# The first expert stage of a four-layer vision tower: another routing front, another combine, and wide products ahead of ten sums

## The chip, the cores and the metric

The kernel runs on one core of one Trainium2 chip. The metric is the device time of one execution in microseconds; lower is better. Engines: TensorE (PE, its weight loads PEld), VectorE (DVE), ScalarE (ACT), GpSimd (POOL) and SyncE (SP, which here only issues DMAs).

## The reference

The tower has four layers of attention and feed-forward on 16 images of 65 positions, so 1040 tokens of 128 features. The change is in the feed-forward of layer 0, a two-level mixture of experts: 2 of 4 groups for each token, in each group 2 of 8 experts, and a layer norm for each group.

```
gw = _topk_gate(x @ wg_group, GK, G)
z = _layernorm(x, ln_g, ln_b)
out = jnp.zeros_like(x)
for g in range(G):
    iw = _topk_gate(z @ wg_inner[g], EK, E)
    moe = jnp.zeros_like(z)
    for e in range(E):
        h = jax.nn.relu(z @ W1[g, e] + b1[g, e])
        moe = moe + iw[:, e:e + 1] * (h @ W2[g, e] + b2[g, e])
    y = _layernorm(z + moe, gln_g[g], gln_b[g])
    out = out + gw[:, g:g + 1] * y
return out.reshape(b, t, d) + inp
```

## The kernel before

The nine stages (tokens, then attention and experts four times) follow one another; at the end of each, `Stage.close` clears its semaphores on POOL and puts a barrier over all engines. Within a stage each engine has its own program in written order, and only semaphores join them. Activations are kept transposed, 128 features by 1040 tokens; tokens are also cut into 10 tiles of 104 (TW, TILES).

The first expert stage (`stage_ffn0`) has three parts.

*Routing.* After the two norms and the logits, `top2` finds the best two of 8 for every token and for 5 sets (4 groups, and the groups themselves). A scan and three products (`route_place_pe`) give each token its place within its expert; experts are laid out in tiles of 128 slots, at most 64 tiles. Each token has 4 slots (2 groups x 2 experts), index v. `route_slots_dve` makes for each v a table of tiles (`tile_hot`, 104 x 640) and one of lanes (`in_hot`, 104 x 1280), `route_hot_pool` multiplies `tile_hot` by the token's number, and `route_hot_pe` multiplies the two tables into bank 7, ten products for each v. The result is the row number of every slot (`ids`). `in_hot` has two buffers, so the third lane table waits for the first block of products. Beside it POOL computes gates (`place_weights`, `both`), TensorE turns them (`gates_pe`) and makes from them six scales (`f0_gg`, L2491) and three shifts (`f0_gb`, L2497) of the norms after the experts.

*Tiles.* For each of 64 tiles: POOL gathers 128 rows by `ids`, SP loads the expert's 514 KB of weights (8 ahead), TensorE turns the rows and multiplies, ScalarE applies relu, VectorE copies, SP stores the 128 result rows in DRAM.

*Combine.* POOL's queue has, after its last row gather, a wait until all used tiles are stored (a number read from `stored_i`), and then 40 gathers of 104 result rows, in the order of the token tiles, 4 for each. ScalarE multiplies one (`scaled`), VectorE multiplies and adds the other (`summed`, 4 buffers each), TensorE adds the turned sum into six banks that hold the bias product already; 20 sums, two for each tile, one for each chosen group. When all are there, six units (three column chunks by two groups) pass centre product, square, mean product, reciprocal root, then on POOL root times scale, on VectorE the product, on POOL the addition to `core.h`, alternately:

```
for u, (c, g) in enumerate(units):
    pool.wait_ge(tot_rstd, u + 1)
    nc.gpsimd.tensor_tensor(part(scale, u), rstd(u), part(scale, u), ALU.mult).then_inc(tot_scaled, 1)
    if u >= 1:
        finish(u - 1)
```

`keep_warm(core, pe, bank, n)` issues n products of 128x128 by 512 columns into a bank that nobody reads. The stage has two before the tile loop and seven at its end.

## Time and profile before

| | us |
|---|---|
| median of 3 runs | 833.09 (830.76 to 833.19) |
| profiled execution | 829.62 |
| its span | 827.8 |
| TensorE busy | 639.7 (77%) |
| VectorE, ScalarE, POOL busy | 342.6, 309.0, 282.3 |
| first expert stage, from the start of its first product to that of the next stage | 118.4 to 359.8 |

The times of a row are the start from the span's beginning and the length. "x14" means that rows of one group are merged; a float32 product is two instructions each of LDWEIGHTS and MATMUL. In brackets stands how long the engine had been idle and who released it. PEclk is the granted clock of TensorE: 1.00 is 2.4 GHz, 0.50 is 1.2 GHz.

### The profile page before, as it was taken

How to read it: one execution, taken by the hardware profiler on the slowest of the kernel's cores; microseconds unless marked ns; L12 is line 12 of the kernel's file. 1: busy time of each engine (PE TensorE's matmuls, PEld its weight loads, DVE VectorE, ACT ScalarE, POOL GpSimd, SP SyncE). 2: the span in 40 equal slices, each digit the busy share in tenths (PEclk: the TensorE clock that was granted, in tenths of full speed). 3: DMA queues.
4: the chain of work that ended last, by engine and by line, in shares of the span. 5: the costliest groups of instructions: out<-in, count | busy, mean ns of one | idle time of the engine just before them, and what ended most of it. 6: DMA issues, size and time to landing. Idle time of an engine off the chain costs nothing. (4 is left out here: it accounts for less than half of the span.)

```text
span 827.8 us, 17490 instructions
## 1 busy us (share of the span) xinstructions
PE 639.7 (77%) x5947; PEld 482.6 (58%) x5947; DVE 342.6 (41%) x886; ACT 309.0 (37%) x741; POOL 282.3 (34%) x294
## 2 busy tenths in 40 slices
PE   8888872789999992758955993697839967883886
PEld 3344541569999971325834991355528835561775
DVE  0258538612222232224453221254364425756664
ACT  0455242236655641234252661363402226131341
POOL 0001002657644576500007507232046170003750
PEclk9999896579999975879985995695659997985998
DMA  9900000539999921000017951000068610036660
GB/s 290 353 3 3 3 1 26 205 91 355 366 359 343 327 64 34 2 0 2 3 27 248 338 176 45 11 2 2 20 198 245 189 49 9 1 125 215 201 197 27
DMA packets 59267, 106.64 MB, mean 129 GB/s; under 512 B 8564, under 2 KB 35892, under 8 KB 58564
## 3 DMA queue, kind: packets, MB, share of 16 engines
q1 hardware_dynamic: 52036, 92.07, 33.0%
q0 software_dynamic: 7168, 13.72, 5.6%
q8 instruction: 41, 0.67, 0.3%
q14 instruction: 22, 0.18, 0.1%
HBM read 91.48 MB, written 14.26 MB: 128 GB/s over the span
## 5 line engine op out<-in xcount | busy, mean ns | idle before, releaser
L564 PE MATMUL banks<-f_xTt,f_w 128*128 128x128 f32 x1152 | 160.3, 285 | 7.7 <-DVE f_sums L3010 7.7
L544 POOL DMA_INDIRECT f_rows<-z_rows,f_ids x144 | 136.2, 946 | 82.4 <-PE banks L556 40.0
L564 PEld LDWEIGHTS banks<-f_xTt,f_w 128*128 128x128 f32 x1152 | 146.5, 199 | 11.8 <-issue 9.6
L611 ACT ACTIVATE f_hid<-banks,f_w 128x128 f32<-128x128 f32 x352 | 100.4, 368 | 78.6 <-PE banks L564 78.6
L573 PE MATMUL banks<-f_w,f_hid 128*128 128x128 f32 x800 | 109.1, 277 | 2.5 <-DVE f_hid L2837 2.1
L573 PEld LDWEIGHTS banks<-f_w,f_hid 128*128 128x128 f32 x800 | 98.4, 192 | 6.1 <-issue 3.7
L706 POOL DMA_INDIRECT f_got<-y_rows,f_slot_i x80 | 78.4, 980 | 67.1 <-POOLq L701 33.4
L639 DVE COPY f_y<-banks 128x128 f32<-128x128 f32 x112 | 32.7, 292 | 145.4 <-PE banks L573 139.4
L424 POOL TENSOR_TENSOR f_tile_hot<-f_tile_hot,token_h 104x640 f16<-104x640 f16 (+2 forms) x10 | 19.7, 1984 | 159.3 <-DVE f_tile_hot L464 159.1
L622 ACT ACTIVATE f_silu<-banks 128x512 f32<-128x512 f32 (+1 forms) x56 | 28.3, 505 | 81.5 <-PE banks L564 81.5
L744 PE MATMUL banks<-small,f_summed 104*128 104x104 f32 x80 | 24.1, 452 | 37.8 <-DVE f_summed L728 36.9
L633 DVE COPY f_xTt<-banks 128x128 f32<-128x128 f32 x144 | 40.7, 283 | 29.7 <-PE banks L556 28.4
L556 PE MATMUL banks<-small,f_rows 128*128 128x128 f32 x144 | 41.2, 286 | 9.8 <-DMA f_rows<-z_rows,f_ids 7.4
L744 PEld LDWEIGHTS banks<-small,f_summed 104*128 104x128 f32 x80 | 18.7, 320 | 44.2 <-DVE f_summed L728 39.4
L179 ACT ACTIVATE sq<-banks 128x346 f32<-128x346 f32 (+3 forms) x33 | 15.2, 459 | 67.8 <-PE banks L166 66.5
L556 PEld LDWEIGHTS banks<-small,f_rows 128*128 128x128 f32 x144 | 21.3, 148 | 14.2 <-DMA f_rows<-z_rows,f_ids 9.1
L3010 DVE TENSOR_REDUCE f_sums<-f_silu 128x512 f32 (+1 forms) x32 | 22.0, 688 | 10.8 <-ACT f_silu L622 10.5
L238 PE MATMUL banks<-small 128*128 128x512 f32 x42 | 24.7, 732 | 0.6 <-ACT rstd L2546 0.6
L166 PE MATMUL banks<-zT,small 128*128 128x346 f32 (+1 forms) x42 | 18.1, 574 | 8.0 <-PEq L93 7.8
L170 PE MATMUL banks<-sq,small 128*128 128x346 f32 (+3 forms) x66 | 23.5, 496 | 0.0
L166 PE MATMUL banks<-hT,small 128*128 128x346 f32 (+3 forms) x18 | 8.8, 645 | 14.9 <-PEq L93 14.9
L170 PEld LDWEIGHTS banks<-sq,small 128*128 128x128 f32 x66 | 14.6, 221 | 9.0 <-issue 3.8
(456 smaller groups left out, 1010.0 us busy)
## 6 DMA issues: line engine op xcount, KB each, us to landing
f_w<-in_f_experts SPq DMA_DIRECT2D x88, 514.0 KB, 5.1
f_w<-in_f_experts SPq DMA_DIRECT2D x24, 384.0 KB, 4.5
f_w<-in_f_w SPq DMA_DIRECT2D x32, 256.0 KB, 3.2
y_rows<-f_y SPq DMA_DIRECT2D x112, 64.0 KB
y_rows<-zero SPq DMA_DIRECT2D x1, 4096.0 KB, 28.2
f_down<-in_f_w SPq DMA_DIRECT2D x1, 4096.0 KB, 13.3
f_rows<-z_rows,f_ids POOLq DMA_INDIRECT x144, 5.2
z_rows<-f_ztok SPq DMA_DIRECT2D x4, 520.0 KB
```

Source lines behind the costliest of these rows:

```text
L166: nc.tensor.matmul(core.bank[c][:, 0:w], core.w("centre"), src[:, o:o + w], start=True, stop=True).then_inc(core.ln_centred, 1)
L170: nc.tensor.matmul(core.bank[3 + c][:, 0:w], core.w("mean"), core.sq[:, o:o + w], start=True, stop=True).then_inc(core.ln_var, 1)
L544: pool.indirect_dma_start(r.rows[j % r.ring][:], None, core.z_rows, bass.IndirectOffsetOnAxis(ap=r.ids[:, j:j + 1], axis=0)).then_inc(r.ro ...
L556: nc.tensor.transpose(core.bank[b % 2][:, 0:SLOTS], r.rows[b % ring][:], core.w("ident")).then_inc(r.turned, 1)
L564: mm = nc.tensor.matmul(core.bank[2 + b % 2][:, m * SLOTS:(m + 1) * SLOTS], r.w[b % UN][:, m * D:(m + 1) * D], r.xT[b % 2][:], start=True, ...
L573: mm = nc.tensor.matmul(core.bank[4 + b % 2][:, 0:D], r.hid[b % 2][:, m, :], r.w[b % UN][:, (up + m) * D:(up + m + 1) * D], start=(m == 0) ...
L611: nc.scalar.activation(r.hid[b % 2][:, m, :], core.bank[2 + b % 2][:, m * SLOTS:(m + 1) * SLOTS], func, bias=r.w[b][:, 2 * r.hm * D + m:2 ...
L622: core.nc.scalar.activation(silu[b % 2][:], core.bank[2 + b % 2][:, 0:n], ACT.Silu).then_inc(silu_ready, 1)
L633: nc.vector.tensor_copy(r.xT[b % 2][:], core.bank[b % 2][:, 0:SLOTS]).then_inc(r.xT_copied, 1)
L639: nc.vector.tensor_copy(r.y[b % YB][:], core.bank[4 + b % 2][:, 0:D]).then_inc(r.y_out, 1)
L706: pool.indirect_dma_start(cb.got[v][i][:], None, r.y_rows, bass.IndirectOffsetOnAxis(ap=r.slot_i[:, at:at + 1], axis=0)).then_inc(cb.got_l ...
L744: nc.tensor.matmul(out, cb.summed[q % 4][:], core.w("ident", TW)[:, 0:TW], start=bias is None, stop=bias is None or i % 4 == 3 or i == TIL ...
```

## The change

- Which of a token's two chosen groups is the first is no longer that with the larger score but that with the lower number; POOL computes it as `sel` from the sum of both choices in five small operations. The first of the two is never the last group, so `stored_i` has two limits of four values: tiles of all but the last group's 8 experts, and all tiles.
- The two weights come from two sigmoids on ScalarE instead of exp, addition, reciprocal and a product.
- The multiplication of `tile_hot` by the token goes from POOL to VectorE in this stage. `in_hot` has as many buffers as there are v. In all expert stages the next tile table is made before the lane table.
- The scale products are put two by two between the blocks of counting products. The shift is one product of the summed gates for each chunk, read by VectorE and added to `core.h` before the tile loop; the two wide products before the loop are gone.
- POOL's six small operations for `weight` are in its queue behind the 16th row gather.
- POOL gathers the 20 pairs' rows of the first groups, then of the second groups. `scaled` and `summed` have 8 buffers (the row buffers).
- A unit is now (group, up to 4 token tiles). Its sums, total, centre product, square, mean product, root and finish are written out one unit behind the other. VectorE does the product with the scale, that with the root and the addition; POOL has nothing behind its gathers.
- Ahead of each of the ten sums of the second groups stand two wide products into bank 0. Three follow at the end instead of seven.

The core of the diff:

```diff
+    def tile(k):
         nc.vector.tensor_tensor(r.tile_hot[k][:], core.iota_h[:, 0:nt].unsqueeze(1).broadcast_to([TW, TILES, nt]),
                                 r.slot_tile_h[:, k, :].unsqueeze(2).broadcast_to([TW, TILES, nt]),
                                 ALU.is_equal).then_inc(r.tile_hot_set, 1)
-        if k >= 2:
-            dve.wait_ge(r.hot_used, k - 1)
+        if times_token:
+            dve.wait_ge(r.tile_hot_set, k + 1)
+            nc.vector.tensor_tensor(r.tile_hot[k][:], r.tile_hot[k][:],
+                                    core.token_h[:].unsqueeze(2).broadcast_to([TW, TILES, nt]),
+                                    ALU.mult).then_inc(r.tile_hot_ready, 1)
...
+    tile(0)
+    for k in range(r.v):
+        if k + 1 < r.v:
+            tile(k + 1)
+        lane(k)
...
-            place_weights(nc.gpsimd, step, top)
+            step(nc.gpsimd.tensor_tensor(either[:], any_of[:, :, 0:1], any_of[:, :, 1:2], ALU.add))
+            step(nc.gpsimd.tensor_tensor(sel[:, 1, :, 1:2], any_of[:, :, 0:1], any_of[:, :, 1:2], ALU.mult))
+            step(nc.gpsimd.tensor_tensor(sel[:, 1, :, 2:3], any_of[:, :, 2:3], either[:], ALU.mult))
+            step(nc.gpsimd.tensor_copy(sel[:, 1, :, 3:4], any_of[:, :, 3:4]))
+            step(nc.gpsimd.tensor_tensor(sel[:, 0], any_of, sel[:, 1], ALU.subtract))
+            pool.sem_inc(sel_ready, 1)
...
-            route_hot_pool(core, r, pool)
...
+            tiles_pool(core, r, pool, weights)
+            pool.wait_ge(r.stored_ready, 1)
+            for g in range(2):
+                for b in range(YB):
+                    at = pool.value_load(r.stored_i[0:1, g * YB + b:g * YB + b + 1], min_val=16,
+                                         max_val=16 + r.nt // YB * 16)
+                    pool.wait_ge(r.y_stored[b], at)
+                    pool.sem_inc(r.pairs_stored, 1)
+                pool.wait_ge(r.pairs_stored, (g + 1) * YB)
+                for i in range(TILES):
+                    for v in range(2 * g, 2 * g + 2):
...
-            keep_warm(core, pe, 6, 2)
+            for b in range(3):
+                if b:
+                    pe.wait_ge(scale_copied, 6)
+                nc.tensor.matmul(core.bank[6 - b][:, 0:wide(b)], core.small[SUM_AT:SUM_AT + G0, gb_at:gb_at + D],
+                                 cb.gatesT[1][SUM_AT:SUM_AT + G0, cols(b)], start=True, stop=True).then_inc(shift_ready, 1)
...
+            def add(u):
+                g, i0, n = units[u]
+                for i in range(n):
+                    q = g * TILES + i0 + i
+                    if g:
+                        keep_warm(core, pe, 0, 2)
+                    pe.wait_ge(cb.summed_ready, q + 1)
+                    nc.tensor.matmul(core.bank[u][:, i * TW:(i + 1) * TW], summed[q % RING],
+                                     core.w("ident", TW)[:, 0:TW], start=False, stop=(i == n - 1)).then_inc(cb.summed_used, 1)
...
+            for u in range(len(units)):
+                add(u)
+                if u >= 1:
+                    variance(u - 1)
+                centre(u)
+            variance(len(units) - 1)
+            keep_warm(core, pe, 0, 3)
...
+            def finish(u):
+                part = total[units[u][0]][:, cols(u)]
+                dve.wait_ge(tot_rstd, u + 1)
+                nc.vector.tensor_tensor(part, part, core.rstd[:, cols(u)], ALU.mult).then_inc(tot_normed, 1)
+                dve.wait_ge(tot_normed, u + 1)
+                step(nc.vector.tensor_tensor(core.h[:, cols(u)], core.h[:, cols(u)], part, ALU.add))
```

On TensorE, at the front, the rows of before (36-row and 4-row gate products, L407 the counting products, L2491 the scales, L2497 the shifts, L238 the wide products) and those of the changed kernel (L2524 scales, L2537 shifts):

```order
L679 MATMUL banks<-small,f_both 36x104 x20
L407 MATMUL banks<-f_tile_hot,f_in_hot 128x64 x10
L2491 MATMUL banks<-f_gatesT,small 128x348 x2
L2491 MATMUL banks<-f_gatesT,small 128x346 x4
L407 MATMUL banks<-f_tile_hot,f_in_hot 128x64 x10
L2497 MATMUL banks<-f_gatesT,small 128x348 x2
L2497 MATMUL banks<-f_gatesT,small 128x346 x4
L407 MATMUL banks<-f_tile_hot,f_in_hot 128x64 x20
L238 MATMUL banks<-small 128x512 x2
```

and after:

```order
L407 MATMUL banks<-f_tile_hot,f_in_hot 128x64 x10
L2524 MATMUL banks<-f_gatesT,small 128x416 x2
L407 MATMUL banks<-f_tile_hot,f_in_hot 128x64 x10
L2524 MATMUL banks<-f_gatesT,small 128x208
L2524 MATMUL banks<-f_gatesT,small 128x416
L407 MATMUL banks<-f_tile_hot,f_in_hot 128x64 x10
L2524 MATMUL banks<-f_gatesT,small 128x416
L2524 MATMUL banks<-f_gatesT,small 128x208
L407 MATMUL banks<-f_tile_hot,f_in_hot 128x64 x10
L2537 MATMUL banks<-f_gatesT,small 128x416 x2
L2537 MATMUL banks<-f_gatesT,small 128x208
```

The last block of counting products stood behind twelve side products and stands behind six; the shifts are behind it.

On TensorE at the combine, before (L739 bias products, L744 sums, L2510 centre, L2517 mean):

```order
L739 MATMUL banks<-f_gatesT,small 128x416 x2
L739 MATMUL banks<-f_gatesT,small 128x208
L744 MATMUL banks<-small,f_summed 128x104 x20
L2510 MATMUL banks<-xT,small 128x348
L2510 MATMUL banks<-zT,small 128x348
L2517 MATMUL banks<-sq,small 128x348 x2
L2517 MATMUL banks<-sq,small 128x346 x4
L238 MATMUL banks<-small 128x512 x7
```

and after, from the end of the first groups on (L2550 sums, whose input `summed` lies in the row buffers; L2557 centre, L2564 mean):

```order
L2564 MATMUL banks<-sq,small 128x416
L2557 MATMUL banks<-xT,small 128x208
L238 MATMUL banks<-small 128x512 x2
L2550 MATMUL banks<-small,f_rows 128x104
L238 MATMUL banks<-small 128x512 x2
L2550 MATMUL banks<-small,f_rows 128x104
L238 MATMUL banks<-small 128x512 x2
L2550 MATMUL banks<-small,f_rows 128x104
L238 MATMUL banks<-small 128x512 x2
L2550 MATMUL banks<-small,f_rows 128x104
L2564 MATMUL banks<-sq,small 128x208
L2557 MATMUL banks<-zT,small 128x416
```

All twenty sums stood in one row ahead of the first centre product; now each unit's centre and mean products stand between the sums, and two wide products ahead of each sum of the second groups.

On VectorE at the tables, after (L465 compare, L470 times token, L475 lane table):

```order
L465 TENSOR_TENSOR f_tile_hot<-iota_h,f_slot_tile_h 104x640
L470 TENSOR_TENSOR f_tile_hot<-f_tile_hot,token_h 104x640
L465 TENSOR_TENSOR f_tile_hot<-iota_h,f_slot_tile_h 104x640
L470 TENSOR_TENSOR f_tile_hot<-f_tile_hot,token_h 104x640
L475 TENSOR_TENSOR f_in_hot<-iota_h,f_slot_in_h 104x1280
```

Before, compare and lane table alternate, four of each, and the multiplication is POOL's.

## Rows read from the trace of the kernel before

**Rows 1.** The page's first line: the span.

```profile
span 827.8 us, 17490 instructions
```

**Rows 2.** Timeline of the routing: start us, us, engine line op out<-in xcount [idle before<-releaser].

```profile
139.54 0.49 DVE L450 SCALAR_TENSOR_TENSOR f_place<-f_tiles_to,banks 104x320 f32<-104x320 f32 x1
...
140.91 0.83 DVE L2583 TENSOR_TENSOR f_inner_at<-f_tophot,f_place 104x640 f32<-104x640 f16 x1 [0.15 <-DVE f_topweight L283]
140.96 0.92 POOL L287 TENSOR_TENSOR f_topweight<-f_topex,f_topweight 104x50 f32<-104x50 f32 x1 [14.11 <-DVEq L2582]
...
149.04 3.63 PE L679 MATMUL banks<-small,f_both 104*36 104x104 f32 x20 [9.16 <-POOLq L2434]
...
153.13 7.30 PE L2491 MATMUL banks<-f_gatesT,small 4*128 4x348 f32 x12
...
161.12 1.49 DVE L469 TENSOR_TENSOR f_in_hot<-iota_h,f_slot_in_h 104x1280 f16<-104x1280 f16 x1 [4.14 <-PE banks L407]
...
168.24 1.25 PE L407 MATMUL banks<-f_tile_hot,f_in_hot 104*128 104x64 f16 x20
...
170.96 1.15 POOL L544 DMA_INDIRECT f_rows<-z_rows,f_ids  x1 [10.67 <-DVE f_ids L480]
...
173.84 0.30 PE L556 MATMUL banks<-small,f_rows 128*128 128x128 f32 x1 [1.21 <-DMA f_rows<-z_rows,f_ids]
```

**Rows 3.** Windows of the side products; PE, PEld, DVE, ACT, POOL busy, PEclk, DMA share, GB/s.

```profile
153.00:160.40 7.40, 7.40 (x17) 3.89 (x15) 3.98 (x3) 2.32 (x6) 5.37 (x9) 0.50 0.96 387
```

**Rows 4.** Groups of instructions by form, 118 to 350: shapes xcount | busy us, mean ns.

```profile
L469 DVE TENSOR_TENSOR f_in_hot<-iota_h,f_slot_in_h 104x1280 f16<-104x1280 f16 x4 | 7.1, 1764 | 4.1 <-PE banks L407 4.1
...
L464 DVE TENSOR_TENSOR f_tile_hot<-iota_h,f_slot_tile_h 104x640 f16<-104x640 f16 x4 | 6.3, 1578 | 0.0
...
L274 DVE TENSOR_TENSOR f_tophot<-index_h,f_topfirst 104x400 f16<-104x400 f16 x2 | 1.1, 574 | 0.1
```

**Rows 5.** Timeline, first and last products of the tile loop.

```profile
175.42 1.87 PE L564 MATMUL banks<-f_xTt,f_w 128*128 128x128 f32 x8
...
296.38 1.95 PE L573 MATMUL banks<-f_w,f_hid 128*128 128x128 f32 x16
```

**Rows 6.** Timeline, POOL's gathers and the last scaled row.

```profile
263.81 0.94 POOL L544 DMA_INDIRECT f_rows<-z_rows,f_ids  x1 [0.95 <-PE banks L556]
274.98 0.99 POOL L706 DMA_INDIRECT f_got<-y_rows,f_slot_i  x1 [10.23 <-DMA y_rows<-f_y]
...
325.15 0.98 POOL L706 DMA_INDIRECT f_got<-y_rows,f_slot_i  x1 [0.30 <-issue]
...
327.72 0.69 ACT L720 ACTIVATE f_scaled<-f_got,f_weight 104x128 f32<-104x128 f32 x2 [4.43 <-DMA f_got<-y_rows,f_slot_i]
```

**Rows 7.** Timeline of the combine and the next stage's start.

```profile
298.81 4.36 PE L739 MATMUL banks<-f_gatesT,small 36*128 36x416 f32 x12 [0.48 <-DVE f_y L639]
...
303.10 3.31 PE L744 MATMUL banks<-small,f_summed 104*128 104x104 f32 x14
...
329.57 0.59 DVE L2601 TENSOR_TENSOR zT<-banks,zT 128x416 f32<-128x416 f32 x1
...
343.11 6.28 PE L238 MATMUL banks<-small 128*128 128x512 f32 x14 [0.64 <-ACT rstd L2546]
...
349.13 0.91 POOL L2454 TENSOR_TENSOR hT<-hT,zT 128x346 f32<-128x346 f32 x1 [0.17 <-POOL hT L2454]
359.84 3.65 PE L166 MATMUL banks<-hT,small 128*128 128x352 f32 x6 [10.46 <-PEq L93]
```

**Rows 8.** Timeline, end of the second expert stage and start of the next.

```profile
532.82 1.65 DVE L2712 TENSOR_TENSOR zT<-zT,f_total 128x348 f32<-128x348 f32 x3
...
536.15 1.99 PE L166 MATMUL banks<-zT,small 128*128 128x348 f32 x6 [1.08 <-PEq L93]
```

**Rows 9.** Windows in the centre and mean products, columns as in rows 3.

```profile
302.00:303.00 1.00, 1.00 (x3) 0.33 (x1) 0.00 (x0) 0.00 (x0) 0.92 (x1) 0.50 0.20 53
...
336.00:337.00 1.00, 1.00 (x5) 0.64 (x4) 0.00 (x0) 0.46 (x1) 0.00 (x0) 1.00 0.00 0
```

More of the change, by code:

```diff
@@ L546, in tiles_pool, with tiles_pe @@
                                 ).then_inc(r.rows_loaded[j % r.ring], 16)
-def tiles_pe(core, r, pe):
+        if between is not None and j == r.ring - 1:
+            between()
+def tiles_pe(core, r, pe, begin=None):
     nc, hm, up, ring = core.nc, r.hm, r.up, r.ring
@@ L578, in tiles_pe @@
     turn(0, 1)
+    if begin is not None:
+        begin()
     first(0, 0)
@@ L2363, in stage_ffn0 @@
     sb, sem = st.sb, st.sem
-    r = Routed(nc, st, core, G0 * E0, 4, 2 * H0 + HM, HM, HM, True, 2 * UN)
-    cb = Combine(st, r, 2, NG)
+    r = Routed(nc, st, core, G0 * E0, 4, 2 * H0 + HM, HM, HM, True, 2 * UN, bounds=2)
+    SUM_AT = 64
+    cb = Combine(st, r, 2, [NG, SUM_AT + G0])
+    got_loaded = [cb.got_loaded, [st.sem(f"got_loaded_more{i}") for i in range(TILES)]]
     GS = G0 + 1
@@ L2428, in _ @@
+            pool.sem_inc(sel_ready, 1)
+            pool.wait_ge(den_set, 2)
+            step(nc.gpsimd.tensor_tensor(top.gates[:], top.oh[0], top.wide(top.weight[0]), ALU.mult))
+            step(nc.gpsimd.tensor_tensor(top.part[:], top.oh[1], top.wide(top.weight[1]), ALU.mult))
+            step(nc.gpsimd.tensor_tensor(top.gates[:], top.gates[:], top.part[:], ALU.add))
             for l in range(2):
-                step(nc.gpsimd.tensor_tensor(both[l][:, :, 0:G0], outer(top.oh[l]),
-                                             outer_one(top.weight[l]).broadcast_to([TW, TILES, G0]), ALU.mult))
+                step(nc.gpsimd.tensor_tensor(both[l][:, :, 0:G0], outer(top.gates[:]), sel[:, l], ALU.mult))
@@ L2457, in _, with weights @@
-            for u, (c, g) in enumerate(units):
-                pool.wait_ge(tot_rstd, u + 1)
-                nc.gpsimd.tensor_tensor(part(scale, u), rstd(u), part(scale, u), ALU.mult).then_inc(tot_scaled, 1)
-                if u >= 1:
-                    finish(u - 1)
-            finish(len(units) - 1)
+            def weights():
+                for l in range(2):
+                    for k in range(2):
+                        step(nc.gpsimd.tensor_tensor(outer_weight[:, l, k], inner_one(top.weight[k]), sel[:, l], ALU.mult))
+                by_pair = outer_weight[:].rearrange("p l k t g -> p (l k) t g")
+                step(nc.gpsimd.tensor_tensor(by_pair[:, :, :, 0:2], by_pair[:, :, :, 0:2], by_pair[:, :, :, 2:4], ALU.add))
+                nc.gpsimd.tensor_tensor(weight[:].unsqueeze(3), by_pair[:, :, :, 0:1], by_pair[:, :, :, 1:2],
+                                        ALU.add).then_inc(weight_ready, 1)
@@ L2511, in _, with centre, variance @@
+            def centre(u):
+                pe.wait_ge(total_ready, u + 1)
+                nc.tensor.matmul(core.bank[u][:, 0:wide(u)], core.w("centre"), total[units[u][0]][:, cols(u)],
                                  start=True, stop=True).then_inc(tot_centred, 1)
-            for u, (c, g) in enumerate(units):
-                o, w = CH[c]
+            def variance(u):
                 pe.wait_ge(tot_squared, u + 1)
@@ L2603, in _, with scale_centred @@
-            for u, (c, g) in enumerate(units):
-                dve.wait_ge(tot_scaled, u + 1)
-                nc.vector.tensor_tensor(part(total, u), core.bank[u][:, 0:CH[c][1]], part(scale, u),
-                                        ALU.mult).then_inc(tot_normed, 1)
+            dve.wait_ge(r.turned, r.nt)
+            dve.wait_ge(shift_added, 3)
+            dve.wait_ge(scale_copied, 6)
+            def scale_centred(u):
+                dve.wait_ge(tot_squared, u + 1)
+                step(nc.vector.tensor_tensor(total[units[u][0]][:, cols(u)], core.bank[u][:, 0:wide(u)],
+                                             scale[units[u][0]][:, cols(u)], ALU.mult))
@@ new lines, in finish @@
+            def finish(u):
[4 more added lines that the diff above has]
+                step(nc.vector.tensor_tensor(core.h[:, cols(u)], core.h[:, cols(u)], part, ALU.add))
+            for u, (g, i0, n) in enumerate(units):
+                for i in range(i0, i0 + n):
+                    q = g * TILES + i
+                    dve.wait_ge(cb.scaled_ready, q + 1)
+                    if q >= RING:
+                        dve.wait_ge(cb.summed_used, q - RING + 1)
+                    nc.vector.scalar_tensor_tensor(summed[q % RING], cb.got[2 * g + 1][i][:], weight[:, 2 * g + 1, i:i + 1],
+                                                   scaled[q % RING], ALU.mult, ALU.add).then_inc(cb.summed_ready, 1)
+                dve.wait_ge(cb.sum_ready, u + 1)
+                nc.vector.tensor_tensor(total[g][:, cols(u)], core.bank[u][:, 0:wide(u)], core.z[:, cols(u)],
+                                        ALU.add).then_inc(total_ready, 1)
+                if u >= 2:
+                    finish(u - 2)
+                if u >= 1:
+                    scale_centred(u - 1)
@@ L2607, in stage_ffn0 @@
+            finish(len(units) - 2)
+            scale_centred(len(units) - 1)
+            finish(len(units) - 1)
     st.close()
```

209 lines of the change are left out of this document (101 added, 108 removed).

## The prediction

> **What bounds the kernel now.** I read the page's first lines for the span (827.8 us [rows 1]; the execution itself took 829.62 us, 1.8 us lie around the span), then the timeline of the first expert stage, which lasts from 118.4 to 359.8. It has three parts with three limits.
>
> At the front, routing, the list of row numbers is done when the last counting product ends at 169.49, and POOL gathers the first rows at 170.96 [rows 2]. VectorE has its last table ready at 162.61 (161.12 + 1.49), and TensorE stands between: six gate products take 7.30 us from 153.13 and the six shift products as much again, at a granted clock of 0.50 although TensorE is busy all the time [rows 2, 3]. So the front is set by TensorE's side products, and before them by the gates, which reach TensorE only at 149.04 because POOL begins them at 140.96.
>
> In the middle is the loop over 64 tiles, from 175.42 to 298.33 [rows 5], 1.89 us a tile on TensorE with no gaps. The diff does not touch its body; I keep it at 122.9 us.
>
> At the end POOL gathers the result rows, 40 times, one each 1.28 us: its last row gather is at 263.81, it waits for the last used tile until 274.98, and its last gather starts at 325.15 [rows 6]. TensorE has nothing to do for most of that time, the sums come pair by pair with the gathers, and six normalisations follow only after the last of them, handed back and forth between POOL and VectorE until 350.04. The next stage starts at 359.84, 9.8 us after POOL's last instruction [rows 7]. The end of the second expert stage, where POOL was long done, costs 1.7 us from the last VectorE add (534.47) to the next stage (536.15) [rows 8].
>
> **Front.** Division and reciprocal leave VectorE (the two sigmoids are on ScalarE): its work after the place table starts at 140.07 instead of 140.91, 0.8 us earlier [rows 2], so the expert numbers are out at 144.8. POOL's gates start on the sigmoids at about 138.3 instead of 140.96. Of the 8.1 us on POOL until the transposes start, one 0.9 us multiply goes and a small copy comes: gates ready at about 145.5, gatesT copied at 149.7 (3.63 us of transposes, 0.5 for the last copies). Five small selection operations on POOL come before the sigmoids and lie beside VectorE's place chain.
>
> VectorE now does 4 times: table, its multiply by the token, lane table. The token multiply of 640 elements has no row of its own on VectorE. Bounds: 574 ns per 400 elements of the same access (L274) gives 0.81 us; 1578 ns is what the table compare of the same size takes beside POOL [rows 4]. I take 0.81 because POOL is idle from 145.5 on; the compare gets the same. With 1.49 us per lane table the four rounds take 4 x (0.81 + 0.81 + 1.49) = 12.4 us and 0.5 of waits, so the last lane table is ready at about 157.7. TensorE: the first lane table at 149.8, ten products 0.7; three pairs of gate products of 416+416, 208+416 and 416+208 columns at 7.30/6/348 = 3.5 ns a column: 2.9, 2.2 and 2.2; three more blocks of 0.7. It ends at 159.8 (VectorE alone would allow 158.4). That is 9.7 us before 169.49. Upper bound of the time: if VectorE stays at the crowded means (8 x 1.58 + 4 x 1.76 = 19.7 us [rows 4]) the end is 165.1, a gain of only 4.4.
>
> On the contention: POOL's work beside VectorE is seen to stretch the lane table from 1.49 to a mean of 1.76 us [rows 2, 4]. The Trainium skill (GPSIMD Engine Reference, Key points) says that POOL shares its SBUF interfaces with VectorE and that they collide when VectorE reads two SBUF inputs. By that rule the token multiply on VectorE is free of POOL as soon as POOL's gates end, and the gain is the 9.7; without it, it is the 4.4. The rows agree with the rule.
>
> The shift products (1040 columns, 3.6 us) now come after the last block, 159.8 to 163.4, and three VectorE adds end near 163.9. They are covered by the first row gather, which needs 2.9 us from its start (173.84 against 170.96 before, now about 164.2 against 161.3). The keep-warm products before the loop go too; the two first tiles ran slow with them (1.87 us for eight [rows 5]), so nothing is lost: at worst one more slow tile, 0.8 us. Eight weight loads are issued 0.8 us earlier and were all in by 160.4 (DMA share 0.96 until then [rows 3]). Loop: 165.8 to 288.7, front gain 9.6 us.
>
> **Result gathers.** POOL's queue: 16 row gathers, the six small weight operations (about 2 us, 18 us ahead of need), 48 row gathers, the last at 254.2. Then 20 gathers for the lower groups, whose tiles (all but the last group's experts) are stored by then: 50 tiles are used, tile 45 is done at 255. They end near 281. The wait for the last used tile (265.3 now) is over, so the other 20 follow directly: 281.8 to 307.2, last rows usable at 308.8 (2.6 us after the last start, as 327.72 against 325.15 [rows 6]). Against before 19 us earlier.
>
> **Combine, now pipelined by unit.** After the loop: bias products 4.4 us [rows 7], 289.1 to 293.5. First groups: ten sums at 0.47 us (3.31 us for 14 instructions, two a sum), three centre and two variance products, with two waits for VectorE's 0.6 us sums. At the low clock a 416-column product costs 1.45, at the high one 0.72. Done between 302.5 and 305.4; I take 303.5.
>
> Second groups: ahead of each of ten sums stand two products of 512 columns. The seven such products at the end of the stage before are fourteen instructions in 6.28 us at the high clock [rows 7]: 0.43 to 0.45 us an instruction, 0.86 to 0.90 a product. Ten pairs: 17.2 us, each step with its sum 2.05. TensorE is fed all the time, and in before the clock was back at 1.00 about 3 us into the centre products [rows 9]; I count them at the high clock. Four, four and two steps make 20.5 us; between the units stand variance, VectorE's total and centre, 1.6 + 1.8 us. Last sum at 327.4. Rows are there from 308.8, so TensorE, not POOL, sets the end, and the wide products lie wholly on the path: the change adds a wait of 17 us in a stretch in which only about 5 would have been spent waiting for rows. Then VectorE: total 0.4, two finishes 1.2, scale 0.6, last scale 0.4 and last finish 0.8, in all about 5 us with waits. Stage ends at 332.5 to 333.0 (the three last wide products end beside it).
>
> **Stage change.** POOL is done 25 us before. I take the 1.5 us of the second stage's end instead of 9.8. Next stage starts at 334.3 against 359.84, 25.5 us earlier. Its first six products ran cold (3.65 us) and run in 1.99 where the gap was short [rows 7, 8]: another 1.7. In the other expert stages both tables now precede the lane tables; POOL's two multiplies stay in one piece, 0 to 0.3 us. Sum: 27.2 us. Own time 829.62 - 27.2 = 802.4; the median of the runs shown, 833.09, is 3.5 above the profiled execution: 805.9. I say 805.
>
> **Rivals.**
> The 9.8 us at the stage's end belong to the stage and not to POOL's late work. For it: no row says what POOL does in them. Against: every other stage change whose last work is on other engines takes under 2 us. Price 8.3, time 814. Chance 0.17.
> The front stays crowded: 5.3 us of gain missing, time 811. Speaks for it that small VectorE operations beside POOL took three times as long. Chance 0.06.
> The wide products cost nothing because rows come later than I say. Then the last sum is at 309.3 and the next stage at 315: 787. Against: 10 pairs need 17 us of TensorE whatever the rows do, and gathers were 1.28 us apart without exception. Chance 0.05.
> Slower: the clock stays at its low level in the second half of the combine. Bias products of 36 rows let it fall in before (0.50 from 302 on). A pair then costs 3.4 and a step 3.9 us: last sum near 349.5, stage end 352.7, and with the long stage change 362.5: 836, slower. It decides from a step of 3.6 us on. The Trainium skill (TensorE: Matmul & The Clock Gate, What's actually happening) says activity releases the clock; by it this does not happen, and [rows 9] agree. Chance 0.03. With the short change it would be 827, chance 0.04.
>
> **Chances.** Forecast 0.65. A measurement of this kernel tells 0.3% (2.5 us) from no change. Faster 0.96, same 0.01, slower 0.03. Range 794 to 816: it takes in the gap that stays (814), the crowded front (811), and 10 us below for a first half that is warm or VectorE's tail being shorter.
>
> **What would show it.** First row gather near 161, loop end near 289, last result gather near 306, L238 products 2 x 10 at 0.43 us an instruction with clock 1.00, the sums waiting for nothing but these; next stage 1.5 us after the last add. It is wrong if sums wait for ScalarE or DMA, or if the clock there reads 0.50.

## The result, and the profile after

The changed kernel takes 806.0 us (median of 4 runs, 800.5 to 806.7) where the kernel before takes 832.1 us in the same session; the ratio is 0.967 with a 95% interval of 0.963 to 0.972. The profiled execution took 806.72 us with a span of 804.9 us, against 829.62 and 827.8 [rows 1].

Times in a stage are compared below as distances, since the stage itself starts at a different time in each execution: its first product stands between 117.3 and 124.1 us in the fourteen profiled executions, at 118.39 in the kernel before and at 119.13, 0.74 us later, in the changed kernel. The expert numbers come 27.0 us behind that product in the kernel before and 26.3 us behind it in the changed kernel and all experiments.

The front, in the timeline of the routing (start us, us, engine, line, operation, out<-in, count, [idle before <- what ended it]):

```profile
145.32 3.62 PE L696 MATMUL banks<-small,f_both 104*36 104x104 f32 x20 [3.61 <-POOLq L2469]
...
145.43 0.21 DVE L461 TENSOR_SCALAR f_expert<-banks 1x64 int32<-1x64 f32 x1
...
146.41 0.82 DVE L470 TENSOR_TENSOR f_tile_hot<-f_tile_hot,token_h 104x640 f16<-104x640 f16 x1
...
154.74 2.89 DVE L475 TENSOR_TENSOR f_in_hot<-iota_h,f_slot_in_h 104x1280 f16<-104x1280 f16 x2
...
160.10 0.71 PE L407 MATMUL banks<-f_tile_hot,f_in_hot 104*128 104x64 f16 x10
160.75 3.83 PE L2537 MATMUL banks<-f_gatesT,small 4*128 4x416 f32 x6
...
162.29 1.15 POOL L557 DMA_INDIRECT f_rows<-z_rows,f_ids  x1 [17.17 <-DVE f_ids L492]
...
166.55 1.99 PE L579 MATMUL banks<-f_xTt,f_w 128*128 128x128 f32 x8
```

The gates reach TensorE 3.7 us earlier than in [rows 2], the first gather starts 8.7 us earlier and the tile loop 8.9 us [rows 5]; counted from the stage's first product the loop starts 9.6 us earlier (47.4 us behind it instead of 57.0). TensorE and VectorE now run nearly abreast: the last lane table ends at 157.63, the last counting block starts at 160.10, right behind the scale products.

The combine, on TensorE, against [rows 7]:

```profile
287.40 1.95 PE L588 MATMUL banks<-f_w,f_hid 128*128 128x128 f32 x16
289.82 4.62 PE L2568 MATMUL banks<-f_gatesT,small 36*128 36x416 f32 x12 [0.47 <-DVE f_y L656]
294.38 2.03 PE L2550 MATMUL banks<-small,f_rows 104*128 104x104 f32 x8
297.18 1.75 PE L2557 MATMUL banks<-xT,small 128*128 128x416 f32 x2 [0.77 <-DVE xT L2692]
...
306.26 0.52 PE L2557 MATMUL banks<-xT,small 128*128 128x208 f32 x2
306.62 1.88 PE L238 MATMUL banks<-small 128*128 128x512 f32 x4
308.33 0.37 PE L2550 MATMUL banks<-small,f_rows 104*128 104x104 f32 x2
308.53 1.90 PE L238 MATMUL banks<-small 128*128 128x512 f32 x4
...
329.44 0.37 PE L2550 MATMUL banks<-small,f_rows 104*128 104x104 f32 x2
```

The same stretch in windows (us, busy us of PE, PEld, DVE, ACT and POOL with counts, granted clock, DMA share, GB/s): up to the first sum, the first groups, and the second groups with the tail.

```profile
289.35:294.40 5.05, 4.58 (x13) 2.46 (x13) 1.43 (x5) 3.14 (x9) 3.83 (x5) 0.81 0.25 68
294.40:306.60 12.20, 11.13 (x31) 7.65 (x31) 5.13 (x13) 3.52 (x10) 9.46 (x10) 0.52 0.16 45
306.60:334.50 27.90, 26.40 (x81) 13.50 (x80) 11.46 (x28) 5.80 (x15) 2.52 (x3) 1.00 0.02 6
```

In the first groups TensorE is busy 11.1 of 12.2 us at a granted clock of 0.52, nearly all at its lower level (1.2 GHz). In the second groups it is at 1.00, and no sum waits for rows: each pair of wide products and its sum take 1.94 us.

The stage change, against the end of [rows 7]:

```profile
334.16 0.37 DVE L2681 TENSOR_TENSOR hT<-hT,zT 128x208 f32<-128x208 f32 x1
336.44 0.21 POOL L1441 MEMSET a_v<- 128x64 f32 x1 [26.71 <-POOLq L93]
```

So it takes 1.9 us instead of 9.8, and the next stage's first six products take 1.99 us instead of 3.65, the 1.99 of [rows 8].

Where the 22.9 us of the profiled execution come from: 9.6 in the front, of which 0.7 are lost because this execution came to the stage later, 0.1 in the loop, 14.4 between the loop's end and the next stage (47.1 us instead of 61.5), of which 7.9 are the stage change, and 1.7 for the warm start. That is 25.0, as the next stage's last normalised column shows (366.52 before, 341.50 now). The 6.5 us of the combine that are not the stage change are what the new order of units and the earlier gathers win less what the wide products cost (13.4 us, below); no run takes the new order of units back, so its share is not shown. Later in the next stage 2.5 us are lost again: TensorE's clock falls for 7 us, about 38 us into the stage, while the engine is busy without a gap. At this place of the stage there is no dip in the trace before nor in five of the experiments (without wide products, with four, with the GpSimd add, without the last three, and with the shifts ahead); the other seven have one of 3 or 7 us.

```profile
374.00:377.00 3.00, 3.00 (x34) 2.67 (x37) 0.59 (x1) 0.71 (x2) 0.00 (x0) 0.57 0.00 0
377.00:380.00 3.00, 3.00 (x92) 2.88 (x88) 0.37 (x2) 0.14 (x1) 0.00 (x0) 0.50 0.03 5
```

### The profile page after: what moved, and what is told of

It is laid out like the page before. It is cut to its first block and busy times, and to the rows that moved or that the text cites. A ratio compares the mean times of both kernels' runs of the same rounds, so it can differ in the third digit from the quotient of the medians.

```text
span 804.9 us, 17553 instructions
## 1 busy us (share of the span) xinstructions
PE 648.0 (80%) x5969; PEld 486.1 (60%) x5969; DVE 347.6 (43%) x904; ACT 308.0 (38%) x739; POOL 264.0 (33%) x284
## 5 line engine op out<-in xcount | busy, mean ns | idle before, releaser
L424 POOL TENSOR_TENSOR f_tile_hot<-f_tile_hot,token_h 104x240 f16<-104x240 f16 (+1 forms) x6 | 12.5, 2098 | 159.6 <-DVE f_tile_hot L465 159.6
L2493 POOL DMA_INDIRECT f_got<-y_rows,f_slot_i x40 | 39.6, 990 | 14.4 <-issue 11.3
L238 PE MATMUL banks<-small 128*128 128x512 f32 x70 | 36.8, 654 | 0.0
L761 PE MATMUL banks<-small,f_summed 104*128 104x104 f32 x40 | 12.7, 458 | 22.3 <-DVE f_summed L745 22.0
L761 PEld LDWEIGHTS banks<-small,f_summed 104*128 104x128 f32 x40 | 9.5, 319 | 26.1 <-DVE f_summed L745 23.0
L407 PE MATMUL banks<-f_tile_hot,f_in_hot 104*128 104x64 f16 (+2 forms) x100 | 5.5, 207 | 19.2 <-POOL f_tile_hot L424 17.6
```

The lines of the kernel that those rows point to most:

```text
L238: core.nc.tensor.matmul(core.bank[bank][:, :], core.w("ident"), core.small[:, 0:512], start=True, stop=True)
L2493: pool.indirect_dma_start(cb.got[v][i][:], None, r.y_rows, bass.IndirectOffsetOnAxis(ap=r.slot_i[:, at:at + 1], axis=0)).then_inc(got_load ...
```

## Experiments

All ratios are to the kernel before, from four to six executions of each changed kernel. The changed kernel's ratio is 0.967. Where no ratio is given there was one execution, and only distances within its profile are read: the times of single executions scatter by more than what is looked for (800.5 to 806.7 us for the changed kernel).

### How much the wide products cost

```
-                    if g:
-                        keep_warm(core, pe, 0, 2)
```

> The changed kernel without the twenty wide products ahead of the second groups' sums; all else as it is. Theory (they lie on the path): the second groups start at 306.6 as in the changed kernel, the last rows are there at about 311.4 (last gather 308.75 and 2.6 us), the last sum ends near 312.5 instead of 329.8, the five microseconds of tail after it stay or grow by up to 3 at the low clock. The next stage starts 14 to 17 us earlier, about 320 to 322; own time about 790, ratio to the kernel before about 0.949. Rival (the wide products pay for themselves by the clock): the granted clock stays at 0.50 from 294 to the stage's end and into the next stage, whose sixteen first products then take twice as long; the time comes within 3 us of the changed kernel, ratio 0.964 to 0.971.

Measured: 788.25 us, ratio 0.948 (0.943 to 0.953). From the loop's end (290.56) to the next stage 32.2 us instead of 47.1: 14.9 us. Its timeline at the last rows and the end:

```profile
312.61 0.40 ACT L2615 ACTIVATE f_rows<-f_got,f_weight 104x128 f32<-104x128 f32 x1 [1.06 <-DMA f_got<-y_rows,f_slot_i]
...
315.42 0.73 PE L2548 MATMUL banks<-small,f_rows 104*128 104x104 f32 x4 [0.54 <-DVE f_rows L2687]
...
320.51 0.38 DVE L2679 TENSOR_TENSOR hT<-hT,zT 128x208 f32<-128x208 f32 x1
322.79 0.21 POOL L1441 MEMSET a_v<- 128x64 f32 x1 [11.75 <-POOLq L93]
```

ScalarE now waits for the last rows: without the wide products the gathers and VectorE set the end (VectorE is busy 11.9 of the last 14.4 us). The clock does not fall for it; in the second groups it reads 1.00 although TensorE stands idle for 4.2 of 14.4 us:

```profile
306.50:320.90 14.40, 10.22 (x40) 6.12 (x40) 11.92 (x29) 5.74 (x15) 3.62 (x4) 1.00 0.07 17
```

One and four wide products (the same line with 1 and with 4):

> One wide product ahead of each of the ten second sums instead of two. Theory (on the path, 0.87 us each): each step takes 1.1 us instead of 1.95, the second groups' part shrinks by 8.5 us, its last sum falls near 321.3; rows end at 311.4 and do not bind. Next stage about 328, ratio to the kernel before about 0.957, half way between none and two. Rival (clock): a single product no longer holds the clock at 1.00, the steps take 2 us again and the time is that of the changed kernel.

> Four wide products ahead of each second sum instead of two. Theory (on the path): 20 more at 0.87 us, 17.4 us: next stage near 353.9, own time about 824, ratio to the kernel before about 0.989. Rival (TensorE waits in the steps for rows or for VectorE, so that more products fill idle time): less than 8 us more.

Measured with one: 796.67 us, ratio 0.959 (0.955 to 0.963), 37.8 us from the loop's end to the next stage. With four: 823.88 us, ratio 0.989 (0.982 to 0.996), 62.8 us. A step with its sum in the run with one, and in the run with four:

```profile
307.58 1.05 PE L238 MATMUL banks<-small 128*128 128x512 f32 x2
308.46 0.36 PE L2550 MATMUL banks<-small,f_rows 104*128 104x104 f32 x2
```

```profile
314.05 3.62 PE L238 MATMUL banks<-small 128*128 128x512 f32 x8
317.51 0.37 PE L2550 MATMUL banks<-small,f_rows 104*128 104x104 f32 x2
```

Steps of 1.09, 1.94 and 3.66 us: 0.86 us for each wide product, all of it on the path once the rows no longer bind. The distances are 32.2, 37.8, 47.1 and 62.8 us. Part of each is the first groups, which ended 17.4 us after the loop in the changed kernel's profile and 15.8 to 16.0 us after it in these three runs, by when the clock came back. From the end of the first groups to the next stage it is 16.3, 22.0, 29.7 and 46.8 us. From none to one per step the end moves by 5.7 and not 8.6 us, since without any the rows bind; from one to two by 7.7, in part since with one the first sum still waits for VectorE (below); from two to four by 17.2, the full 20 times 0.86.

```profile
306.19 0.47 PE L2550 MATMUL banks<-small,f_rows 104*128 104x104 f32 x2 [0.29 <-DVE f_rows L2689]
```

The rival, that these products pay for themselves by the clock, is out in these runs.

### What makes the stage change long

GpSimd is given one small add behind the stage's last VectorE add (`h_done` is a new semaphore that VectorE raises there):

```
+            pool.wait_ge(h_done, 1)
+            step(nc.gpsimd.tensor_tensor(sel[:, 1], sel[:, 0], sel[:, 0], ALU.add))
```

> The changed kernel with one small GpSimd add (104 partitions x 40 elements) after the stage's last VectorE add; nothing reads it. Theory (a stage whose last work is GpSimd tensor work is followed by 8 us more until the next starts, as 9.76 us of the kernel before against 1.9 of the changed one): the next stage starts at about 344.5 instead of 336.4, its first six products run at the low clock (3.65 instead of 1.99), together 9 to 10 us; ratio to the kernel before about 0.979. Rival (the 9.8 us belonged to the size of the last add, to its memory traffic or to the queue of forty gathers that had only just ended): the small add costs its own 0.4 us and the time stays within 1 us of the changed kernel.

Measured: 814.36 us, ratio 0.979 (0.973 to 0.985).

```profile
335.84 0.37 DVE L2684 TENSOR_TENSOR hT<-hT,zT 128x208 f32<-128x208 f32 x1
336.36 0.25 POOL L2498 TENSOR_TENSOR f_sel<-f_sel 104x40 f16<-104x40 f16 x1 [23.70 <-DVEq L2704]
346.61 0.22 POOL L1441 MEMSET a_v<- 128x64 f32 x1 [10.01 <-POOLq L93]
346.65 3.80 PE L166 MATMUL banks<-hT,small 128*128 128x352 f32 x6 [9.80 <-PEq L93]
```

A 0.25 us add on 40 columns brings back both the ten microseconds and the cold start. The size of the last add is out as a cause, and so is that the gathers had only just ended, for 23.7 us lie between them and the add. Whether the add matters at all was asked next, by the wait alone (only the first of the two lines):

> The changed kernel in which GpSimd, after its last gather, waits for the stage's last VectorE add and does nothing else; the run with one small GpSimd add there had 10.0 us from that add to the next stage. Theory (it is the tensor work): without the add the stage change stays at 1.9 us, or 2.2 with the signal; next stage near 336.5, ratio to the kernel before 0.967. Rival (it is GpSimd's late arrival at the stage's end, whatever it did last): next stage near 346, 10 us after the signal, ratio about 0.979.

Measured: 820.89 us, ratio 0.984 (0.978 to 0.990).

```profile
337.77 0.37 DVE L2683 TENSOR_TENSOR hT<-hT,zT 128x208 f32<-128x208 f32 x1
348.20 0.21 POOL L1441 MEMSET a_v<- 128x64 f32 x1 [33.69 <-SPq L1438]
```

Here my theory fell and the rival holds: 10.1 us from VectorE's last add to the next stage although GpSimd did nothing but wait. It is GpSimd's arrival at the end of its program part, and not its work, that counts. The trace also shows what fills the time. Each engine's part ends with a DRAIN in its queue, and GpSimd's is the long one. Its record at this stage's end in the run that waits, the run with the add, the kernel before and the changed kernel (duration ns min/median/max, first and last start us):

```profile
L2439 POOLq DRAIN  x1: 8554/8554/8554, 338.4 to 338.4; - x1
L2439 POOLq DRAIN  x1: 8554/8554/8554, 336.8 to 336.8; - x1
L2415 POOLq DRAIN  x1: 9521/9521/9521, 349.1 to 349.1; - x1
L2438 POOLq DRAIN  x1: 24337/24337/24337, 294.0 to 294.0; - x1
```

In the last two the record begins while the engine still works; it ends at 358.6 and at 318.3. In all four it ends 8.6 to 8.8 us after GpSimd's last work (350.04 before, 309.73 in the changed kernel) or last wait, and where it is the last to end, the next stage starts 1.2 us behind it: that makes the ten. In the changed kernel it was through 16 us ahead of VectorE. In the run without wide products GpSimd's last gather ended at 311.04 and the DRAIN at 319.6, 1.3 us ahead of VectorE's last add, and the stage change took 1.9 us; so there it costs nothing.

Other stages of the same trace drain in less time. The second expert stage has 44 gathers on GpSimd where this one has 104, and its DRAIN ends at 503.1, 3.7 us after the last of them:

```profile
L2720 POOLq DRAIN  x1: 19058/19058/19058, 484.0 to 484.0; - x1
```

In the last expert stage, with 32, it is 4.0 us, and in the attention stages, which have none, 0.1 us. So the number of gathers that GpSimd has issued in a stage may set the length. No run changed that number, and why the DRAIN lasts is not shown.

The times of this run are some 7 us above those of the one with the add; in the profile 4 us of that lie behind the stage change, where the clock dips (0.71 and 0.86 in the windows from 388 to 404, 1.00 in the other run).

The three wide products at the stage's very end, taken out (`keep_warm(core, pe, 0, 3)`), in one execution (804.2 us):

> The changed kernel without the three wide products at the stage's end. Theory (they keep TensorE's clock up over the 1.9 us of stage change): the next stage's first six products take up to 3.65 us as after the long change of the kernel before, instead of 1.99. Rival (the short change alone keeps the clock): they take 1.99 and nothing moves.

```profile
334.03 3.39 PE L166 MATMUL banks<-hT,small 128*128 128x352 f32 x6 [3.49 <-PEq L93]
```

3.39 instead of 1.99 us: TensorE stood idle for 3.5 us instead of 1.3 and the next stage began at the lower clock. The stage change itself became 0.4 us shorter, and from VectorE's last add to the next stage's last normalised column it takes 8.4 instead of 7.1 us. These three earn 1.3 us between these two executions, for they lie beside VectorE's tail.

### The gathers' two bounds

Both halves of the result gathers wait for the last used tile: `[GE, GE]` for `[GE - E0, GE]`.

> Both halves of the result gathers wait for the last used tile, as in the kernel before; the wide products stay. The first result gather starts near 267 instead of 258.3 and the last near 317 instead of 308.75. Theory (with the wide products TensorE and not the rows sets the end): the rows of second sum i are there at about 296.5 + 2.56 i, the sum itself runs at 308.3 + 1.95 i or later, so nothing waits and the time stays: next stage 336.4, ratio 0.967. Rival (the earlier gathers are what shortens the combine): the end moves by the 8 us, ratio about 0.976.

Measured: 807.57 us, ratio 0.968 (0.962 to 0.974); the first result gather started at 268.71, the last at 319.33, and the distance from the loop's end (291.80) to the next stage was 45.6 us. Counted from the loop's end these gathers are 8 us later than the changed kernel's, and the second groups and the stage change take the 29.7 us that they take there. Eight microseconds of earlier gathers are worth nothing while the wide products stand ahead of the sums. Without them:

> No wide products ahead of the second sums, and both halves of the result gathers wait for the last used tile. In the run without the wide products and with two bounds the last gather ended at 311.0, the stage's last add at 320.9, the next stage began at 322.8. Theory (without the wide products the rows set the end, and GpSimd must have come to the stage's end some 10 us before the next begins): the last gather ends near 320.3 as in the run with one bound, the last add near 327 to 329, but the next stage begins only near 330.3 to 331, ten microseconds after GpSimd's last gather; 8 us more than with two bounds, ratio to the kernel before about 0.957. Rival A (only rows and VectorE count): stage change 1.9 us, next stage 329. Rival B (the split bound is worth nothing here too): 323.

Measured: 798.57 us, ratio 0.959 (0.955 to 0.962), 10 us more than without wide products and with both bounds (0.948). Its profile, of the slowest of its five executions (806.22 us):

```profile
324.18 0.40 ACT L2615 ACTIVATE f_rows<-f_got,f_weight 104x128 f32<-104x128 f32 x1 [2.22 <-DMA f_got<-y_rows,f_slot_i]
...
329.78 4.30 PE L238 MATMUL banks<-small 128*128 128x512 f32 x6
...
330.97 0.37 DVE L2679 TENSOR_TENSOR hT<-hT,zT 128x208 f32<-128x208 f32 x1
335.35 0.21 POOL L1441 MEMSET a_v<- 128x64 f32 x1 [12.79 <-POOLq L93]
```

The rows bind, as expected. From the loop's end to the next stage it takes 41.2 us instead of 32.2, so the second bound is worth 9 us here, 2.1 of them in the stage change. The stage change is 4.0 us, but not because of GpSimd, whose last gather ended 12.8 us and whose DRAIN 4.3 us ahead of the next stage: the three last wide products run at the lower clock (4.30 us instead of 2.74) and end at 334.08, 1.3 us ahead of the next stage. With TensorE waiting for rows the clock did fall here, so that it stays up without wide products holds for the run above and not in general. This run doesn't test the ten microseconds of GpSimd.

### The front

The token multiply back on GpSimd, in one execution (809.6 us; the call of `route_hot_pool` ahead of the gathers, `times_token=False`):

> The changed kernel with the token multiply of the four tile tables on GpSimd again. Theory (GpSimd's multiplies beside VectorE stretch its tables): from the expert numbers to the last lane table's end 17.2 us as in the kernel before instead of 12.0, so the last lane table ends near 162.8, TensorE's last block near 163.6 instead of 160.8, the first row gather near 165.1 instead of 162.3; 3 us in all. Rival (no stretching: VectorE just has four multiplies of 0.82 us less): last lane table near 154.5, TensorE is bound by its own products, the first gather stays within 1 us of 162.3.

From the expert numbers (148.01) to the first gather 21.9 us instead of 16.9 (16.1 to 16.9 in the eleven executions whose front is the changed kernel's). All operations on the tile tables together (duration ns min/median/max, first and last start):

```profile
L465 DVE TENSOR_TENSOR f_tile_hot<-iota_h,f_slot_tile_h x4: 801/804/806, 148.1 to 153.2; 104x640 f16<-104x640 f16 x4
L424 POOL TENSOR_TENSOR f_tile_hot<-f_tile_hot,token_h x4: 1248/1249/8849, 149.0 to 160.3; 104x640 f16<-104x640 f16 x4
```

The price of 5 us is even above the theory's 3, but the mechanism is another. VectorE isn't stretched at all: its compares take 0.80 us, and its last lane table ends at 156.77, 8.8 us after the expert numbers and not 17.2. It is GpSimd's first multiply that is held up: begun at 149.03, it took 8.85 us, until VectorE's tables were through, and the three others 1.25 us each. TensorE waited 6.4 us for it.

```profile
157.94 0.72 PE L407 MATMUL banks<-f_tile_hot,f_in_hot 104*128 104x64 f16 x10 [6.42 <-POOL f_tile_hot L424]
```

The six shift products ahead of the fourth counting block, in one execution (801.2 us):

> The changed kernel with the six shift products ahead of the fourth counting block instead of behind it. Theory (at the front's end TensorE is as late as VectorE, and the shift products cost 3.6 to 3.8 us at the low clock): the fourth block ends 2.5 to 3.7 us later, near 163.5 to 164.5, the first row gather near 165 to 166 instead of 162.3. Rival (TensorE has time there, VectorE's last lane table sets the end): first gather within 0.5 us of 162.3.

From the expert numbers (144.24) to the first gather (163.97) 19.7 us, 2.9 more than the 16.9 of the changed kernel: TensorE is the last in the front, and the shift products belong behind the list of rows. From the expert numbers to the first gather the changed kernel is 8.7 us shorter than the kernel before (25.5 us); these two parts of the change were taken back singly, the buffers of `in_hot`, the earlier gates and the order of the tables were not.

### The clock in the first groups

Bias products of each unit directly ahead of its sums, values for GpSimd's waits loaded early, no wide products:

```
-            for u, (g, i0, n) in enumerate(units):
-                nc.tensor.matmul(... core.w("f0_b2", NG) ...)
-            for u in range(len(units)):
+            for u, (g, i0, n) in enumerate(units):
+                nc.tensor.matmul(... core.w("f0_b2", NG) ...)
                 add(u)
```

> No wide products ahead of the second sums; the bias products of each unit stand directly ahead of its sums instead of all six ahead of the first; the eight values that GpSimd loads for its waits on stored tiles are loaded after the first sixteen row gathers. Theory (the combine is set by TensorE's first groups and by GpSimd's last gather together): the first groups end 2.3 us earlier, the first result gather starts 2.5 us earlier, from the end of the tile loop to the next stage 30 us instead of 32.2; own time about 786, ratio to the kernel before about 0.946. Rival (VectorE's work in the tail is what binds, 7.0 of its last 7.8 us busy): less than 1 us.

Measured: 793.59 us, ratio 0.956 (0.951 to 0.960): not faster than the run without wide products alone (0.948). From the loop's end (291.05) to the next stage 32.8 us, against 32.2. The last gather did end 2.3 us earlier, counted from the loop's end (309.27), but nothing waited for it any more. And the first groups took 17.0 us from the loop's end, against 16.0, since the bias products now run at the lower clock:

```profile
291.52 0.93 PE L2569 MATMUL banks<-f_gatesT,small 36*128 36x416 f32 x2 [0.47 <-DVE f_y L656]
...
296.43 1.75 PE L2569 MATMUL banks<-f_gatesT,small 36*128 36x416 f32 x2
```

The last run asks whether the clock hangs on the 36 rows of these products. They read 128 rows instead, with the same columns, in the changed kernel with all its wide products, in one execution (796.3 us; without the bias its result is wrong, so it tests the clock only):

```
-  core.w("f0_b2", NG), cb.gatesT[g][0:NG, cols(u)],
+  core.w("f0_b2", 128), core.z[:, cols(u)],
```

> The changed kernel in which the six bias products read 128 rows (the normalised tokens and whatever stands in the 128 rows of the weight table) instead of the 36 rows of the gates; same number and width. The bias is thereby left out of the sum. Theory (the 36-row products let TensorE's clock fall): the clock stays at 1.00 from the loop's end on, the eight first sums take 1.26 us instead of 2.03, the first centre product 0.97 instead of 1.75; from the loop's end to the end of the first groups' last centre product 14 us or less instead of 17.4, the rest of the combine as it is. Rival (what fell the clock is not the rows of the bias products, since it also fell at 294.7 where only one of them stood ahead of the sums): the clock falls near 294 as before and the first groups take 17.4 us.

```profile
291.43:295.50 4.07, 3.60 (x13) 2.35 (x14) 1.43 (x5) 3.14 (x9) 3.16 (x4) 1.00 0.28 75
295.50:303.00 7.50, 6.43 (x32) 4.43 (x31) 4.66 (x12) 3.74 (x10) 5.67 (x7) 1.00 0.15 42
```

The clock stays at 1.00 (2.4 GHz) and the first groups are done 11.5 us after the loop's end (291.43 to 302.96) instead of 17.4; the next stage starts after 41.2 instead of 47.1 us. So the low clock costs the profiled changed kernel 5.9 us here (4.3 to 4.4 against the experiments with the same first groups, which took 15.8 to 16.0). It is one profile, but in all thirteen others, which have the 36-row products, the clock fell 3 to 5 us behind the loop's end, also where only one of them stood ahead of the first sums. The Trainium skill (TensorE: Matmul & The Clock Gate, What's actually happening) says that activity releases the clock. The profile's busy time does not tell these two cases apart: busy 3.60 of 4.07 us with 128 rows the clock stayed, busy 4.58 of 5.05 us with 36 rows it fell. What changed with the number of rows is also what they hold (tokens and weights instead of gates, most of which are zero), so rows and values are not separated. Padding the first groups' table of gates to 128 rows with zeros would keep the sum; whether the clock stays with zeros was not tried.

## Why the prediction was right

Forecast were 805 us (own time 802.4) and a range of 794 to 816; measured were 806.0 and 806.72.

**Front.** Expert numbers at 144.8: they came at 145.43, but this stage began 0.74 us later; counted from its first product they are 0.7 us earlier than before, and I had forecast 0.6. Not as I had it: five small GpSimd operations lie beside VectorE's place chain, and two of its operations there take 0.65 and 0.70 us (0.23 for a neighbour); behind the place table, with the division gone, 1.8 us are won. Gates ready at 145.5: 145.3. The multiply on VectorE 0.81 us: 0.82. That is luck in part, for the row that I took it from (574 ns for 400 elements) gives 0.92 us in proportion. Last lane table 157.7: 157.63. TensorE's end 159.8: 160.81. First gather 161.3: 162.29. Gain 9.6: 8.9 in the trace's own times, 9.6 counted from the stage's first product. The reason that I gave for choosing 9.7 over 4.4 was half right. GpSimd and VectorE do collide, as the Trainium skill says (GPSIMD Engine Reference, Key points), and the run with the multiply on GpSimd lost 5.0 us. But there GpSimd was the one that waited, where [rows 4] showed VectorE stretched too.

**Gathers.** Last result gather near 306: 308.75. They started at 258.26 and not at 255.2: the front's 0.7, and four value loads that stand between (2.5 us of idle time; with the loads taken earlier it was 0.3). It cost nothing.

**First groups.** This is the term that was mis-sized: done at 303.5, measured 306.6, outside my 302.5 to 305.4. Of the 3.1 us 0.7 are the loop's later end. My value lies between all at the low clock and all at the high one, as if the clock came back within the first groups; it came back at about 306, and at the low clock a centre product of 416 columns takes 1.59 to 1.75 us where I had 1.45. The profiled execution is also the worst: from the loop's end to the end of the first groups it took 17.4 us, and 15.8 to 16.0 in the ten experiments with the same first groups, which would have lain within my bounds.

**Wide products on the path.** 17.2 us and a step of 2.05: a step is 1.94, and the runs with one, two and four confirm 0.86 us each. The forecast that they lie wholly on the path holds with rows in place; what they cost against having none is less, 13.4 us from the end of the first groups on, since without them the rows bind. Rows not binding: shown by the run with one bound, which lost nothing. The last sum ended at 329.81 instead of 327.4: the start was 3.1 us late, the steps won back 1.1, between the units it took 0.4 more.

**Stage change.** 1.5 us instead of 9.8: 1.9, because the three wide products at the end reach 0.65 us past VectorE's last add. I had put the gap down to POOL's late work without saying what fills it; it is mostly the DRAIN behind POOL's last instruction, 8.6 us, whether that is an add, a gather or a wait. The warm start gave the 1.7 us. Next stage 334.3: 336.44.

**The rest.** 2.5 us went in the next stage's clock dip. Of the 4.3 us by which the own time missed, 2.1 are there at the stage change (0.7 from the stage's later start, 2.4 from the first groups, 1.0 won back behind them) and the rest is this dip. That the median came out within 1 us is luck: I added 3.5 us because the profiled execution before lay that far under its median, and the profiled execution after lies 0.7 us over its own, which cancels the 4.3.

The rivals: that the gap stays, that the front stays crowded, that the products cost nothing and that the clock stays low in the second groups didn't happen. What I weighed as low clock did occur, but in the first groups.

The run without the wide products beats both kernels: 788.25 us, 0.948 of before.

## What to carry to other kernels

Products that keep TensorE's clock up cost their full length wherever the engine isn't waiting: read whether the sums behind them wait for anything, and leave them only where another engine's tail covers them, as at this stage's end. Look at the end of a program part for what stands behind each engine's last instruction: here GpSimd's DRAIN of 8.6 us ends the part if the engine works or waits to the last, and costs nothing if it is done that much ahead of the others. A change that frees an engine that isn't the last one, such as the earlier gathers here, gains only once the one ahead of it has gone.

## What the runs showed of the hardware that I had not expected

GpSimd arriving last at this stage's end makes the stage change 10 us, with an add of 40 columns or with nothing but a wait: its DRAIN ends 8.6 to 8.8 us after the last work or wait, and the next stage starts 1.2 us later. Arriving 9.85 us early costs nothing (1.9 us). In the second expert stage, with 44 gathers instead of 104, the DRAIN ends 3.7 us after the last one. One fp16 multiply of 640 elements on GpSimd that is begun while VectorE works through fp16 tables took 8.85 us instead of 1.25. TensorE's clock fell in a stretch in which 4.6 of 5.05 us were busy with products of 36 rows, and stayed when these had 128; in the next stage it also fell for 7 us in a stretch without any gap, in the changed kernel and some of the experiments and not in the others, which was not looked into further.
